# A graph network in one launch: three of five groups of one-hots go to GpSimd and one scaling goes to VectorE, in the first 16 pieces of the messages

**Trace summary.** One profiled execution on the slowest core, in us unless ns is written; L12 is line 12 of the kernel. 1 busy time (PEld: TensorE's weight loads), 2 busy tenths in 40 slices (PEclk: granted clock), 3 DMA queues, 4 the chain that ended last, 5 costly groups with the idle time before them and its releaser, 6 DMA issues. The chain is left out here.

```text
span 4050.3 us, 85362 instructions
## 1 busy us (share of the span) xinstructions
PE 3105.8 (77%) x19190; PEld 2260.8 (56%) x19191; DVE 2954.0 (73%) x7589; ACT 2235.4 (55%) x6097; POOL 2672.8 (66%) x2651
## 2 busy tenths in 40 slices
PE   7875889999998999999999935666664576666750
PEld 2432444444445777777777725656554576666640
DVE  7799889999995555555555527888887687877858
ACT  1422888898985666666666639989995010000004
POOL 1777777777775777777777720038887777777760
PEclk9998999999999999999999977888887788888875
DMA  7433333333335888888888894457765333333241
GB/s 146 123 102 92 105 105 103 95 102 95 100 92 158 262 262 261 261 260 263 261 260 263 261 188 178 197 186 246 266 241 132 96 79 79 78 78 79 73 47 32
DMA packets 329528, 638.70 MB, mean 158 GB/s; under 512 B 54654, under 2 KB 201383, under 8 KB 323719
## 3 DMA queue, kind: packets, MB, share of 16 engines
q0 software_dynamic: 101888, 246.85, 23.2%
q1 hardware_dynamic: 188728, 268.36, 22.1%
q10 hardware_dynamic: 38736, 121.78, 7.9%
HBM read 424.53 MB, written 212.24 MB: 157 GB/s over the span
## 5 line engine op out<-in xcount | busy, mean ns | idle before, releaser
L353 POOL DMA_INDIRECT rec_d<-arena x830 | 853.6, 1028 | 366.8 <-issue 335.1
L813 POOL DMA_INDIRECT arena<-b_tab,arena x880 | 839.3, 954 | 304.9 <-issue 264.3
L834 DVE TENSOR_TENSOR arena<-psum,arena 128x512 f32<-128x512 f32 x440 | 283.3, 685 | 557.1 <-PE psum L939 282.0
L746 PE MATMUL psum<-arena 128*128 128x440 f16 x3360 | 665.5, 350 | 5.6 <-ACT arena L440 4.9
L926 PE MATMUL psum<-weT,arena 128*128 128x256 f32 x1760 | 549.9, 394 | 55.7 <-DVE arena L834 52.1
L440 ACT ACTIVATE arena<-arena 128x128 f16<-128x128 f16 x1680 | 561.6, 386 | 0.3 <-PE psum L746 0.3
L598 DVE TENSOR_SCALAR arena<-iota_t,arena 128x880 f16<-128x880 f16 x840 | 520.3, 664 | 36.5 <-PE psum L746 20.0
L746 PEld LDWEIGHTS psum<-arena 128*128 128x128 f16 x3360 | 316.3, 98 | 352.2 <-DVE arena L598 59.3
L1412 DVE TENSOR_TENSOR arena<-psum,arena 128x258 f32 x880 | 374.5, 426 | 147.6 <-PE psum L1516 140.8
L1516 PE MATMUL psum<-arena,x_sb 128*128 128x129 f32 x2304 | 329.8, 311 | 189.2 <-DVE x_sb L1420 92.9
L929 PE MATMUL psum<-arena 128*128 x2640 | 434.5, 274 | 0.0
(11 more groups left out here) (236 smaller groups left out, 6123.7 us busy)
## 6 DMA issues: line engine op xcount, KB each, us to landing
z_d<-arena ACTq DMA_DIRECT2D x220, 512.0 KB
arena<-z_d SPq DMA_DIRECT2D x44, 2560.0 KB, 9.6
arena<-rec_d SPq DMA_DIRECT2D x220, 260.0 KB
arena<-in_edge_attr SPq DMA_DIRECT2D x83, 640.0 KB, 4.9
arena<-early_d SPq DMA_DIRECT2D x34, 516.0 KB
arena<-b_tab,arena POOLq DMA_INDIRECT x880
rec_d<-arena POOLq DMA_INDIRECT x831, 2.3
early_d<-arena POOLq DMA_DIRECT2D x18, 516.0 KB, 5.7
```

Of the source, the lines that this page charges most:

```text
L353: nc.gpsimd.indirect_dma_start(rec_rows, bass.IndirectOffsetOnAxis(e_idx[:, s, k:k + 1], 0), e_buf[:, s, k, :], None).then_inc(s_es[s], 16)
L746: last = nc.tensor.matmul(bank(4 + 2 * k + h)[:, 0:HALF], hot_lane[:, s, k, :], hot_tile[:, s, h * HALF:(h + 1) * HALF], start=start, stop ...
L813: nc.gpsimd.indirect_dma_start(bg[:, s, k, :], None, b_tab, bass.IndirectOffsetOnAxis(rec[:, s, k, H:H + 1].bitcast(I32), 0)).then_inc(s_b ...
```

**Old kernel.**

- median of 3 runs: 4055.19 us (4053.55 to 4055.21)
- profiled execution, its own time: 4052.06 us
- its span: 4050.3 us
- busy over the span: TensorE 3105.8, VectorE 2954.0, GpSimd 2672.8, ScalarE 2235.4 us
- first 16 pieces: from 2394 us to about 2668 us of the span
- in 2450 to 2550 us: ScalarE 94.8, VectorE 89.4, TensorE 71.7, GpSimd 0.0 us busy; granted TensorE clock 0.85
- in 2850 to 2950 us: ScalarE 92.2, VectorE 86.0, TensorE 67.2, GpSimd 83.5 us busy; granted TensorE clock 0.86

**Computes.**

```python
z = jnp.concatenate([node_feats[src], node_feats[dst], edge_feats], axis=1)
z = z @ W.T + b
mean = jnp.mean(z, axis=0)
var = jnp.mean(jnp.square(z - mean), axis=0)
z = (z - mean) * jax.lax.rsqrt(var + BN_EPS) * gamma + beta
msg = jax.nn.sigmoid(z[:, :H]) * jax.nn.softplus(z[:, H:])
agg = jnp.zeros_like(node_feats).at[src].add(msg)
return node_feats + agg
```

**Change tried.** In the first 16 pieces (`front`), GpSimd makes the one-hots of groups 0, 1 and 2 of each piece, each group once the product that read the same buffer is done, and VectorE those of groups 3 and 4. In the same pieces, VectorE makes `v = v * scale + bias` in place, once the sigmoid of `-v` has read `v`, and ScalarE does not. TensorE waits for a second semaphore, `s_hp`, where GpSimd made the one-hots. The 28 pieces behind are as before.

```diff
+        FRONT = CS * PAUSE
+        BY_POOL = 3
...
+        def hots_by_dve(c, front):
+
+            return c * (CG - BY_POOL) if front else c * CG - FRONT * BY_POOL
...
+                def hots(c):
+                    for g in range(BY_POOL):
+                        wait(pool, s_sc, c * CG + (g - CG + 1))
+                        for k in range(YG):
+                            t = (c * CG + g) * YG + k
+                            last = nc.gpsimd.tensor_scalar(hotf[:, g, k, :], iota1, srcloc[:, bass.ds(t, 1)], None, ALU.is_equal)
+                        last.then_inc(s_hp, 1)
+
+                for c in range(FRONT):
+                    hots(c)
...
-                    for i in range(2):
+                    for i in range(0 if front_pair else 2):
                         v = chunk_half(j + i, 1)
                         wait(act, s_q, c + (i + 1))
                         nc.scalar.activation(v, v, ACT.Identity, bias=bn_t[:, 1:2], scale=bn_s[:, 1:2]).then_inc(s_v, 1)
                     for i in range(2):
+                        if front_pair:
+                            wait(act, s_q, c + (i + 1))
                         nc.scalar.activation(ex[:, i, :, :], ex[:, i, :, :], ACT.Ln, bias=stat[:, 6:7]).then_inc(s_lg, 1)
...
-                def step(c, j, it):
+                def step(c, j, it, front):
                     u, v = chunk_half(j, 0), chunk_half(j, 1)
+                    if front:
+                        dve.wait_ge(s_q, c + 1)
+                        nc.vector.tensor_scalar(v, v, bn_s[:, 1:2], bn_t[:, 1:2], ALU.mult, ALU.add).then_inc(s_v, 1)
                     dve.wait_ge(s_lg, c + 1)
                     dve.wait_ge(s_v, c + 1)
                     nc.vector.scalar_tensor_tensor(v, ex[:, j % 2, :, :], -1.0, v, ALU.mult, ALU.max).then_inc(s_spl, 1)
...
-                        hots(c, g)
+                        if g >= BY_POOL or not front:
+                            hots(c, g)
...
-                    wait(pe, s_hf, n + 1)
+                    if front and g < BY_POOL:
+                        wait(pe, s_hp, c * BY_POOL + (g + 1))
+                    else:
+                        wait(pe, s_hf, hots_by_dve(c, front) + (g + 1 - (BY_POOL if front else 0)))
```

More of the change, by code:

```diff
@@ L975, in chunks @@
             for c in range(CS):
-                step(c, c, 0)
+                step(c, c, 0, True)
             with eng.Fori(1, PAUSE) as it:
                 for j in range(CS):
-                    step(CS * it + j, j, it)
+                    step(CS * it + j, j, it, True)
             if pause is not None:
                 for j in range(after_steps):
-                    step(CS * PAUSE + j, j, PAUSE)
+                    step(CS * PAUSE + j, j, PAUSE, False)
                 pause()
                 for j in range(after_steps, CS if after_steps else 0):
-                    step(CS * PAUSE + j, j, PAUSE)
+                    step(CS * PAUSE + j, j, PAUSE, False)
             with eng.Fori(PAUSE + (1 if after_steps else 0), CHUNKS // CS) as it:
                 for j in range(CS):
-                    step(CS * it + j, j, it)
+                    step(CS * it + j, j, it, False)
+        FRONT = CS * PAUSE
+        BY_POOL = 3
+        s_hp = sem("hot32_by_pool")
+        def hots_by_dve(c, front):
+            return c * (CG - BY_POOL) if front else c * CG - FRONT * BY_POOL
         def chunk_half(j, h):
@@ L1162, in _, with load @@
             def _(sp):
-                def load(c, j, it):
+                def load(c, j, it, front):
                     wait(sp, s_mt, CG * c - CG * (CS - 1))
@@ L1252, in copies, with pair @@
                         nc.scalar.activation(msg[:, r, :], bank(r), ACT.Copy).then_inc(s_mc, 1)
-                def pair(c, j, it):
+                def pair(c, j, it, front_pair):
                     first = isinstance(c, int) and c == 0
@@ L1273, in _ @@
                 for c in range(0, CS, 2):
-                    pair(c, c, 0)
-                with act.Fori(1, CHUNKS // CS) as it:
+                    pair(c, c, 0, True)
+                with act.Fori(1, PAUSE) as it:
                     for j in range(0, CS, 2):
-                        pair(CS * it + j, j, it)
+                        pair(CS * it + j, j, it, True)
+                with act.Fori(PAUSE, CHUNKS // CS) as it:
+                    for j in range(0, CS, 2):
+                        pair(CS * it + j, j, it, False)
                 for c in (CHUNKS - 2, CHUNKS - 1):
@@ L1446, in back, with segment @@
                     last.then_inc(s_mt, 1)
-                def segment(c, j, g):
+                def segment(c, j, g, front):
                     n, r = c * CG + g, ring(j, g)
@@ L1468, in step, with front_hots @@
                         if g >= LAG:
-                            segment(c, j, g - LAG)
+                            segment(c, j, g - LAG, front)
                         elif not (isinstance(c, int) and c == 0):
-                            segment(c - 1, (j - 1) % CS, g - LAG + CG)
+                            segment(c - 1, (j - 1) % CS, g - LAG + CG, front)
+                def front_hots():
+                    pe.wait_ge(s_hp, FRONT * BY_POOL)
                 pe.wait_ge(s_zw, 1)
-                chunks(pe, step)
+                chunks(pe, step, front_hots)
                 for g in range(CG - LAG, CG):
-                    segment(CHUNKS - 1, (CHUNKS - 1) % CS, g)
+                    segment(CHUNKS - 1, (CHUNKS - 1) % CS, g, False)
                 for c, (b0, nb) in enumerate(CH):
```

**Effect.** New time over old: 1.005, so close to no change.

The changed kernel takes 4072.31 us (median of 8 runs, 4067.05 to 4076.11) against 4051.8 us before (8 runs, 4043.1 to 4055.21): 1.005 times as long, 95% interval 1.0039 to 1.0061, some 20 us. The profiled execution took 4076.08 us with a span of 4074.3 us, 24.0 us longer than the span before.

A forecast was written before the change was run, and what follows sets the result against it. ScalarE looked like the bound, VectorE a close second. After the change VectorE's pace, 1.1 us over today, plus 1 us for GpSimd, over some 7.5 pairs gave +16 us; less 5.0 us once, net +11: 4066 us, range 4042 to 4092.

The forecast's parts named there:

- One-hots of groups 0 to 2 only filled time in which VectorE waits for TensorE: In the first 16 pieces, taking these one-hots from VectorE shortens its step by only 0 to 0.2 us.
- ScalarE is the bound by 1.8 us per pair only: In the first 16 pieces, VectorE waits for ScalarE's logarithm only 1.8 us per pair of some 28.9 us.
- the start: At the beginning of the first 16 pieces, the first logarithm comes 5.0 us earlier, once.
- The scaling adds 2.9 us per pair, VectorE's pace goes to 30.0: In the first 16 pieces, two scalings with waits take VectorE's own pace from 27.1 to 30.0 us per pair.
- GpSimd's one-hots beside VectorE's long operations, 1 us per pair: In the first 16 pieces, sharing SBUF costs up to 1.8 us more per pair; half was taken, 1 us.
- The later stages moved with the front: Behind the first 16 pieces, later stages start from the end of this one and move with it.

**Why the prediction was right, and where its sum was wrong.**

It forecast slower, 4066 us with a range of 4042 to 4092; 4072.31 us was measured, 1.005 times the time before. The direction came from the right place: the scaling lies in full in front of what VectorE and TensorE do next, and the one-hots were no saving. That the time came within 6 us is in part luck. Per pair of pieces 2.1 us more were forecast and 5.4 measured. The front ended 29.9 us later and not 11, and then the gathers, which should only have moved with it, gave 7.5 us back.

**The main cause: the scaling in front of VectorE's multiply, by its own length and by a longer stretch of low clock on TensorE behind it.** With the scaling alone moved to VectorE, and all one-hots left there, the kernel was 35 us slower than before. VectorE's scaling delays the multiply of a piece, and with it all that TensorE can do next. In a settled step TensorE stands idle for 6.4 us or more until the multiply has ended, and then its granted clock is 0.50 for about 5.7 us. VectorE's third and fourth add wait 2.0 and 2.1 us for its products, and the step is 17.0 us where it was 14.35. The runs add up: from 28.70 us per pair before, ScalarE's relief took 1.35 us off (27.35 with the scaling made by nobody), and the scaling on VectorE put 6.8 us on (34.14), of which 3.9 us are its own length and 2.8 us longer idle time in front of VectorE's third and fourth add, which need TensorE's products. When TensorE was kept busy with 26 products of zeros per step, with the whole change in place, its clock stayed at 1.00, the pair of pieces fell from 34.08 to 29.34 us (28.70 before the change) and the kernel from 1.005 to 0.9976 times the time before (4072 and 4049 us). So the low clock costs the changed kernel 4.7 us per pair. How much of that the kernel before paid already no run tells: it had low stretches too, at a granted clock of 0.86 against 0.81 after. With ten products per step 4.25 us of idle time were left, and neither clock nor time changed. By the Trainium skill, page "TensorE: Matmul & The Clock Gate", section "HAM oscillation — how this bites in real kernels", a matmul kernel that waits long enough for DMA in every tile starts each tile at the low clock and pays for it each time. The trace agrees in kind, with 0.50 in the first 3.5 us after a multiply; the wait is here for VectorE's multiply and not for DMA.

**"One-hots of groups 0 to 2 only filled time in which VectorE waits for TensorE": right, and shown.** With the scaling alone and all one-hots on VectorE, the pair took 34.14 us, and with the whole change 34.08. With the one-hots alone it took 29.03 us, and before 28.70. At the full clock, the stretch from the multiply's end to VectorE's first operation of the next step was 6.94 us with three groups on GpSimd and 6.9 us with none. By busy time 5.2 us per pair should have come off VectorE; they came back as waits for TensorE in front of the third and fourth add, 2.0 and 2.1 us in the changed kernel.

**"ScalarE is the bound by 1.8 us per pair only": right in kind.** With the scaling made by nobody, the pair fell from 28.70 to 27.35 us, that is by 1.35 us, and not by the 5.0 us that left ScalarE. Of the start 5.0 us were forecast, and 4.8 came: from ScalarE's first sigmoid of the stage to the first softplus it was 14.8 us in place of 19.6. The first softplus stands only 3.4 us earlier in the trace, since the stage itself began 1.4 us later.

**"The scaling adds 2.9 us per pair, VectorE's pace goes to 30.0": this step failed.** It was mis-sized twice. The scaling took 1.87 us and not 1.4, which had been scaled from an operation on 6272 elements at 0.54 ns each; here it was 0.73 ns, and why was not tested. With its wait it is 1.97 us per step, 3.9 us per pair. And the rest of the step was taken to stay as it was. TensorE's idle time and slow start were already in the trace before:

```profile
2646.11 0.83 PE L1445 MATMUL psum<-ident,arena 128*128 128x128 f32 x4 [2.60 <-DVE arena L1347]
```

A longer idle time in front of it needed a price of its own. Without any scaling the step was 13.68 us, with the scaling alone 17.07: 3.4 us for an operation of 1.9. The forecast of the front was 16 us less 5 us; it lost 33.4 us between its first and its 16th softplus.

**"GpSimd's one-hots beside VectorE's long operations, 1 us per pair": it was nothing.** GpSimd's one-hots took 1.07 us each on average and not 0.3, but VectorE's long operations were as long with them as without: the scaling 1.88 and 1.87 us on average, and the pair 34.08 and 34.14 us. GpSimd bore it. Its timeline in the changed kernel, in which VectorE begins the scaling at 2613.91, the softplus at 2615.89 and the multiply at 2618.82, and ends it at 2621.65:

```profile
2608.15 2.34 POOL L1215 TENSOR_SCALAR arena<-iota,srcloc 128x128 f32<-128x128 f32 x4 [0.70 <-PE psum L1489]
2613.93 1.71 POOL L1215 TENSOR_SCALAR arena<-iota,srcloc 128x128 f32<-128x128 f32 x1 [3.45 <-PE psum L1489]
2615.62 0.59 POOL L1215 TENSOR_SCALAR arena<-iota,srcloc 128x128 f32<-128x128 f32 x1
2616.20 2.98 POOL L1215 TENSOR_SCALAR arena<-iota,srcloc 128x128 f32<-128x128 f32 x1
2619.16 2.95 POOL L1215 TENSOR_SCALAR arena<-iota,srcloc 128x128 f32<-128x128 f32 x1
2622.09 0.60 POOL L1215 TENSOR_SCALAR arena<-iota,srcloc 128x128 f32<-128x128 f32 x1
```

A one-hot of GpSimd takes 0.60 us. Three of the twelve in this step take longer, one beside each long operation of VectorE: 1.71 us beside the scaling, 2.98 beside the softplus, 2.95 beside the multiply, and each ends within 0.5 us of that operation's end. By the Trainium skill, page "SBUF — State Buffer", section "Who interferes with whom", a VectorE instruction with two inputs in SBUF and a GpSimd instruction that reads SBUF contend for a shared pair of ports, and the one that issues first blocks the other. The trace agrees for the softplus and the multiply, which have two such inputs: GpSimd waited, and VectorE did not. VectorE can lose too, though not in the whole change: in the kernel with 26 products of zeros a set of four of its one-hots took 1.10 us in place of 0.87, where one of GpSimd had begun just ahead of it. TensorE did not wait for GpSimd's one-hots in any line of the waits.

**The later stages moved with the front, but not in full.** From GpSimd's first gather of stored nodes to its last it was 1236.3 us in place of 1243.7. In the four traces with 192 one-hots on GpSimd it was 1231.8 to 1236.3 us, in the four without them 1241.8 to 1245.6. The median gather of the last stage was 944 to 947 ns in the first and 952 to 955 ns in the second: some 8 ns, times 880 gathers, is 7 us. That is why the kernel lost 20 us and not 28 or more, part of why the scaling alone (4091 us, 35 us slower than before) was slower than the whole change (20 us), and why the one-hots alone were 7 us faster than the kernel before. It goes with the one-hots on GpSimd and is not explained: a single operation of that kind before the gathers left them at 952 ns.

**What to carry to other kernels.**

Before moving work off a busy engine, look at what its next instruction waits for: if it is another engine's product that is itself released late, the moved work was a filler and its removal turns into a wait. Work put in front of the operation that releases TensorE costs its own length and, if the low-clock stretch behind it grows, that stretch too, here 3.4 us for 1.9. Shortening TensorE's idle time by a part need not help: ten products of zeros left 4.25 of 6.4 us idle and brought nothing, 26 left about 1 us and took 4.7 us per pair off. When busy shares of all engines fall together and the kernel gets slower, read one step of the timeline with the granted clock beside it.

**What the runs showed of the hardware that was not expected.**

- More work on TensorE made the kernel faster: 26 products of zeros per step, 5.78 us of them, took 4.7 us off the pair of pieces and 28 us off the front (216.3 us in place of 244.6); ten of them, 2.32 us, nothing.
- The low-clock stretch after the multiply did not follow the idle time before it alone. It was about 2.9 us after 4.42 us of idle time without any scaling, but 5.8 us after 4.25 us with ten products of zeros, and 5.7 us after 6.4 us without them. After 0.8 to 1.15 us, with 26 products, the clock stayed at 1.00. What sets it these runs do not tell.
- The settled step took nearly the same time in three kernels with unlike work in it: 17.07 us with the scaling alone, 17.04 with the whole change, 17.05 with ten products of zeros.
- A one-hot of GpSimd took 0.60 us, and 1.7 to 3.0 us when it ran beside a long operation of VectorE in SBUF. In each settled step this was one for each long operation, so that the average of 1.07 us describes none of them.
- An indirect gather of GpSimd has a median of 944 to 947 ns in kernels in which GpSimd had made 192 one-hots just before and of 952 to 955 ns in the others, although the gathers of the stage ahead of the one-hots are the same in both (means of 953 to 956 ns).
